# An attention step whose sync engine issues the maxima's rows ahead of a later batch's stack reads

### What does this kernel compute?

```python
scores = jnp.einsum('bhqd,bhkd->bhqk', q, k) * scale
attn = jax.nn.softmax(scores, axis=-1)
out = jnp.einsum('bhqk,bhkd->bhqd', attn, v)
```

### Which lines change?

The block that writes and reads the maxima's rows moves ahead of the block that issues the stack reads. The instructions and their waits stay the same, and so does the place of the piece writes.

```diff
@@ -1378,6 +1378,14 @@
 
         def body(s, par):
             u, v1 = par % 2, (par + 1) % 2
+            if live(s + 1):
+                b = s + 1
+                eng.wait_ge(mrow_done, b + 1)
+                after(eng, mstack, b * 16)
+                eng.dma_start(e.bounce_m, e.a_mrow[0:MR, :]).then_inc(mwrote, 16)
+                eng.wait_ge(mwrote, (b + 1) * 16)
+                eng.dma_start(qs[STACK:STACK + M_ROWS, (par + 1) % 4, :, :].rearrange("c h t -> c (h t)"),
+                              e.bounce_m.rearrange("(c g) q -> c (g q)", c=PIECES)).then_inc(mstack, 16)
             if live(s + 3):
                 b, q4 = s + 3, (par + 3) % 4
                 eng.wait_ge(wrote, (b + 1) * (16 * NQK))
@@ -1391,14 +1399,6 @@
                         for c in range(PIECES):
                             k0 = (r * PIECES + c) * AD
                             eng.dma_start(ks[k0:k0 + AD, q4, :, :].rearrange("d h t -> d (h t)"), e.bounce[v1, 1, r].rearrange("(d h) t -> d (h t)", h=AH)).then_inc(stacked, 16)
-            if live(s + 1):
-                b = s + 1
-                eng.wait_ge(mrow_done, b + 1)
-                after(eng, mstack, b * 16)
-                eng.dma_start(e.bounce_m, e.a_mrow[0:MR, :]).then_inc(mwrote, 16)
-                eng.wait_ge(mwrote, (b + 1) * 16)
-                eng.dma_start(qs[STACK:STACK + M_ROWS, (par + 1) % 4, :, :].rearrange("c h t -> c (h t)"),
-                              e.bounce_m.rearrange("(c g) q -> c (g q)", c=PIECES)).then_inc(mstack, 16)
             if live(s + 4):
                 b = s + 4
                 for i in range(NQK):
```

### What did one profiled run look like?

How to read it: one execution, slowest core, us unless ns; L and a number is a source line. 1 busy time by engine, 2 the same in 40 slices (tenths; PEclk the granted TensorE clock), 3 DMA queues, 4 the chain that set the end, 5 groups by cost and what they waited for, 6 DMA issues and landing times.

```text
span 4299.0 us, 99200 instructions
## 1 busy us (share of the span) xinstructions
PE 4023.2 (94%) x29168; PEld 2612.0 (61%) x29168; DVE 3164.7 (74%) x9050; ACT 2474.5 (58%) x5801; POOL 1072.2 (25%) x2197
## 2 busy tenths in 40 slices
PE   6999999899997999998999979999859999999996
PEld 5888888777775555555777746555442344444435
DVE  3666767588886788875888758887556588888848
ACT  3666566455552566665555526666633577777775
POOL 1222222120002455540000034444251111111105
PEclk8999999899997899998999959999985699999999
DMA  3000000000002444440000044444011011111101
GB/s 93 1 0 0 0 0 0 1 1 0 0 0 45 88 89 90 91 85 2 1 0 0 0 86 99 96 95 95 18 24 34 23 31 30 32 33 33 33 8 40
DMA packets 114542, 149.77 MB, mean 35 GB/s; under 512 B 22900, under 2 KB 101916, under 8 KB 102428
## 3 DMA queue, kind: packets, MB, share of 16 engines
q1 hardware_dynamic: 110020, 144.54, 15.7%
q10 hardware_dynamic: 4288, 2.24, 0.2%
HBM read 108.32 MB, written 38.40 MB: 34 GB/s over the span
## 4 chain that ended last, share of the span: by engine, by line
PE 56%; DMA 11%; DVE 5%; issue 4%; POOL 3%; ACT 1%; SPq 1%; DVEq 0%; POOLq 0%; ACTq 0%
PE bank L1110 11%; PE bank L1095 9%; DMA bounce_m<-arena 7%; PE bank L1078 6%; PE bank L634 6%; PE bank L652 6%; PE bank L635 6%; PE bank L1081 3%; PE bank L642 3%; PE bank L1155 2%; DMA arena<-bounce_m 2%; DVE arena L1275 1%; PE bank L1174 1%; DMA bounce<-arena 1%; PE bank L1143 1%
## 5 line engine op out<-in xcount | busy, mean ns | idle before, releaser
L1205 ACT ACTIVATE arena<-bank 128x512 f32<-128x512 f32 x2048 | 1159.8, 596 | 680.2 <-PE bank L1095 653.7
L1277 DVE TENSOR_REDUCE arena<-bank 128x2 f32<-128x512 f32 x1024 | 684.1, 682 | 259.0 <-PE bank L1081 242.2
L1095 PE MATMUL bank<-arena 75*128 75x256 bf16 x4096 | 825.2, 285 | 38.4 <-DMA arena<-bounce_m 33.7
L1275 DVE TENSOR_REDUCE arena<-bank 128x1 f32<-128x512 f32 x1024 | 668.9, 687 | 209.7 <-PE bank L1078 201.2
L1110 PE MATMUL bank<-arena 128*32 128x256 f32 x8192 | 690.2, 410 | 3.3 <-ACT arena L1213 2.8
L198 POOL TENSOR_TENSOR ln_rstd<-ln_var,neg_half 128x2 f32<-128x2 f32 x256 | 178.3, 696 | 1664.4 <-DVE ln_var L193 1663.0
L699 ACT ACTIVATE arena<-bank,x_w 128x128 f32<-128x128 f32 x1152 | 340.2, 367 | 432.3 <-PE bank L635 430.5
L1095 PEld LDWEIGHTS bank<-arena 75*128 75x128 bf16 x4096 | 401.1, 102 | 267.6 <-ACT arena L1205 49.7
L1081 PE MATMUL bank<-arena 72*128 72x256 bf16 x2048 | 420.8, 293 | 32.2 <-DMA arena<-bounce 26.4
L1078 PE MATMUL bank<-arena 72*128 72x512 bf16 x1024 | 427.7, 421 | 23.9 <-DMA arena<-bounce 20.9
L730 DVE SCALAR_TENSOR_TENSOR arena<-bank,x_w,arena 128x128 f32<-128x128 f32 x1152 | 333.6, 346 | 51.0 <-DVE arena L725 42.9
(11 more groups left out here) (172 smaller groups left out, 6771.3 us busy)
## 6 DMA issues: line engine op xcount, KB each, us to landing
arena<-bounce SPq DMA_DIRECT2D x288, 192.0 KB
arena<-bounce SPq DMA_DIRECT2D x576, 64.0 KB
bounce<-arena SPq DMA_DIRECT2D x160, 192.0 KB, 2.1
x_res<-L_attn_a_x SPq DMA_DIRECT2D x4, 1024.0 KB, 9.9
out<-x_res SPq DMA_DIRECT2D x32, 128.0 KB, 1.7
bounce_m<-arena SPq DMA_DIRECT2D x96, 24.0 KB, 7.7
arena<-bounce_m SPq DMA_DIRECT2D x96, 24.0 KB
w<-L_ffn_w SPq DMA_DIRECT2D x3, 512.0 KB, 6.4
```

Source lines behind the costliest of these rows:

```text
L1095: x = nc.tensor.matmul(bank[ST + (h * UH + m) % 2][:, t * T:(t + 1) * T], kk, qs[0:STACK + M_ROWS, u4, h, :], start=True, stop=True)
L1205: nc.scalar.activation(weights[:, w0:w0 + 2, :].rearrange("p t q -> p (t q)"), bank[ST + (h * UH + m) % 2][:, :], ACT.Exp).then_inc(exp_do ...
L1275: o = nc.vector.tensor_reduce(e.a_max[:, u, h * J + m:h * J + m + 1], src[:, :], X, ALU.max)
L1277: o = nc.vector.tensor_reduce(e.a_max[:, u, h * J:(h + 1) * J], src[:, :].rearrange("p (t k) -> p t k", k=T), X, ALU.max)
```

### How fast was the old version?

| what | value |
|---|---|
| time, median of three | 4273.81 us |
| profiled execution, its own time and its span | 4300.88 us, 4299.0 us |
| TensorE busy over the span | 4023.2 us (94%) |
| rope and plain layers' DMA rate in the steady slices | 88 to 91 and 95 to 99 GB/s |
| bytes queued in a rope or plain step | 1152 KB stack reads, 384 KB piece writes, 48 KB maxima |
| write of the maxima's rows, issue to landing, shortest, median, longest | 1.4, 7.7, 10.8 us |
| TensorE waiting for the maxima's read, whole kernel | 33.7 us in 34 waits |
| TensorE waiting for stack reads, rope and plain | 9.7 us in 2 waits and 15.0 us in 4 |
| cross layer, stretch 3230 to 4200 us | 970 us, TensorE busy 949.82 us, no wait for either read |

### What was predicted before the run?

TensorE was taken to bound the rope and plain layers, SyncE's queue nearly as long. A closed loop of about 24.2 us per step at half clock would cost 31 x (6.2 + 7.2) = 415 us; expected 4650 us, range 4490 to 4740.

### Did it help?

Change in run time: +10.4%.

The changed kernel takes 4718.66 us, median of five runs (4681.38 to 4738.24), against 4265.7 us of the kernel before beside it (4256.46 to 4276.55): a ratio of 1.1038, 95% interval 1.0981 to 1.1095, slower by 453 us. Ratios and intervals are formed over the runs and differ a little from the quotient of the two medians, here 1.106. The profiled execution took 4681.38 us, its span 4679.5 us.

A forecast was written before the change was run, and what follows sets the result against it.

The forecast's parts named there:

- The wait that the change puts ahead of the stack reads: Rope and plain steps: stack reads tied to the same step's maxima, transposed only after head 4, closing a loop.
- The length of the loop: Rope and plain steps: 21.3 us at full clock, about 24.2 us at half clock, against 18.0 and 17.0 us.
- its last term: Loop in rope and plain steps: the stack reads, needed at the next step's start, take 12.5 us.
- step start to the maxima's write, half clock at first: Loop's first part in rope and plain steps: 9.5 us at half clock, 6.7 us otherwise.
- TensorE's wait, given as about 4 us: Start of each rope and plain step: TensorE waits about 4 us, longer than the wait followed by half clock.
- The forecast's 17.4 us of TensorE work: TensorE's work per step at full clock: 19.2 us between two starts less the wait of 1.64 us.
- The half clock: Rope and plain loop: 24.2 us at half clock, costing 415 us; full clock throughout, 21.3 us, costing about 235 us.
- What the change was to gain: TensorE's stall for the maxima removed, 33.7 us in 34 waits, with the half clock behind it.
- Its own sum: Rope and plain layers, 31 steps each: 31 x (6.2 + 7.2) = 415 us of added time.
- has room and should not change: Cross layer: half the bytes in steps of some 28 us, so no change.
- The forecast's way to a faster kernel: Stack reads land within 8 us, before step end; stalls and half clock go; about 4145 us; faster had chance 0.06.

### Why the prediction held

**The wait that the change puts ahead of the stack reads was named, and it is the main cause.** The prediction said that the stack reads become tied to the maxima of the same step, which TensorE transposes after head 4, and that this closes a loop over the step: TensorE's first heads, the transpose, the stack reads, and the next step's start, which needs the stacks. The single wait for the copied maxima, put ahead of the stack reads with every transfer left in its old place, took the kernel from 4266.5 to 4711.73 us, as much as the whole change, 4718.66 us. That the two agree so closely is in part chance, as 115.0 us of TensorE's waiting were for the maxima there, which the changed kernel does not wait for. The transpose two heads earlier gave 246 us back. A second pair of transfers of the same 24 KB ahead of the stack reads, without that wait, cost 73 us (17 to 94 by its 95% interval), so the new order of the transfers is a small part.

**The length of the loop came out 1 us short, by its last term.** The forecast was 24.2 us per step at half clock. One step of the changed kernel's trace, from 1656.79 to 1680.97 us, has just that, but it is shorter than most; the medians are 25.20 us (rope) and 25.11 us (plain).

| term of the loop, us | forecast | that step | median of 60 steps |
|---|---|---|---|
| step start to the maxima's write, half clock at first | 9.5 | 8.8 | 9.35 |
| landing of that write | 1.4 to 2 | 1.4 | 1.43 |
| issue of the read, up to the first stack read | 0.4 | 0.7 | 0.67 |
| stack reads to the next step's start | 12.5 | 13.25 | 13.5 |

The last term was mis-sized. The piece writes of the next batch, which the changed kernel issues right behind the stack reads, are not the reason: with only the wait put ahead, they are issued after the stacks have landed, and the term is still 13.3 us at the median. The forecast took 12.5 us from a step of the kernel before, up to a stretch of 2 us (1620 to 1622) in which the DMA engines still moved 10 GB/s; 13.3 us after that step's first stack read, at 1607.75, is 1621.05, within this stretch. So the reading was too coarse by up to 1 us. TensorE's wait, given as about 4 us, was 328.0 us in 62 waits, 5.3 us each. (The forecast's 17.4 us of TensorE work is also 0.2 us less than its own difference, 19.2 less 1.64.)

Over 31 steps each, the mean steps are 24.84 and 24.72 us, against 18.38 and 17.33 us before: 429 us, where 415 were forecast. That these are so close is helped by errors on both sides: the forecast's 24.2 us after and its 18.0 and 17.0 us before are all too short, by 0.3 to 0.6 us.

**The half clock is part of the loss.** The forecast put the loop at 21.3 us without it. With TensorE kept busy by 20 added products per step the kernel took 4633.41 us, 85 us less than without them, and the median rope step 22.18 us instead of 25.20; step start to write was 6.65 us there at the median, as forecast (6.7), and the stacks took 13.5 us instead of 12.5. The clock's rows show 0.50 after the 4.75 us wait of the changed kernel and 1.00 in a step kept busy. The 85 us are not the whole price of the half clock, since four rope steps took 31 to 38 us with the added products, for a reason that stays open. The Trainium skill, page "TensorE: Matmul & The Clock Gate", section "HAM oscillation — how this bites in real kernels", describes a kernel whose wait for DMA drops the clock again before every tile; the trace of the changed kernel agrees, with 0.50 behind the 4.75 us wait and a mean of 0.82 and 0.77 in the rope and plain layers.

**What the change was to gain did come, and was small.** The write of the maxima lands in 1.4 us instead of 7.7 at the median, and the 33.7 us of waiting for maxima are gone. The Trainium skill, page "DMA: Bandwidth & Descriptors", section "Queues, rings and completion order", says that the transfers which one sequencer issues are consumed in order on each of the DMA engines; the two medians agree.

**What was missed.** The forecast of 4650 us lay 69 us below the median. Its own sum, 415 us on top of 4273.81, gives 4689; no term of it accounts for the 39 us less. The measured difference of the medians, 453 us, is 38 us above the 415: 14 of them lie in the steps of the two profiled executions, as above; where the other 24 lie is not known, as the remaining runs left no trace. It expected that the cross layer "has room and should not change", and its step did not, 27.19 us at the median before and after. But the stretch of its 31 steps took 894.86 us in one profiled execution and 858.63 in the other, because of a half-clock spell at its start whose length differs. The clock differs between whole runs too: it was 0.899 in the changed kernel's profiled run of 4681.38 us, and 0.886 to 0.891 in its four others of 4718 us and more; where in those four it was lower is not known. The forecast's way to a faster kernel, stacks landing within 8 us, was far off: they took 13.5 us.

### What carries over to other kernels?

In a queue that issues in order, the order of two blocks is also an order of their waits: whatever stands behind a wait inherits it. Before a transfer is moved ahead, write down when its wait ends within the step and add the duration of everything behind it up to its deadline; here 9.35 + 1.4 + 0.7 + 13.5 us stood against a step of 17 to 18 us. A transfer that is late and small (24 KB, about 1 us of waiting in each of 34 steps) is not worth holding back 1152 KB that can be issued early in the step: in a rope step of the kernel before that began at 1605.33 us, the first of these reads was issued at 1607.75.

### What had not been expected of the hardware

At the start of the cross layer the granted clock stays low while TensorE is busy without a pause. Stretches of 20 us of the kernel before: the stretch, its length, busy time of TensorE, its weight loads, VectorE, ScalarE and GpSimd, then granted clock, DMA share, GB/s.

```profile
3210.00:3230.00 20.00, 2.33 (x5) 0.49 (x5) 1.69 (x3) 0.00 (x0) 2.52 (x5) 0.50 0.44 82
...
3290.00:3310.00 20.00, 20.00 (x100) 6.64 (x98) 9.94 (x17) 8.97 (x16) 3.19 (x6) 0.50 0.04 11
...
3370.00:3390.00 20.00, 20.00 (x97) 7.63 (x94) 9.58 (x18) 9.31 (x18) 0.71 (x1) 0.50 0.01 3
...
3410.00:3430.00 20.00, 20.00 (x182) 9.39 (x181) 16.89 (x34) 14.62 (x30) 3.66 (x7) 1.00 0.11 26
```

After the layer's first loads, with 2.33 us of work in 20, TensorE was busy for the whole of each stretch from 3270 us on, and the clock rose only between 3390 and 3410. In the profile of the changed kernel it rose between 3730 and 3750 us, after full stretches from 3690 us on: 40 to 60 us of them against 120 to 140. And in the six profiles of this study the 31 cross steps took between 839.2 and 894.9 us with the same median step of 27.19 us. What decides the length of that spell was not tried.
